# Setup copies dealt out, squares fed to TensorE in pairs, normalisations regrouped, last statistics read from PSUM

### Which function is being tuned?

```python
K = s4_kernel(Lambda, p, q, B, Ct, step, L)          # a state-space kernel of 64 states, L = 4096
y = irfft(rfft(u, 2*L) * rfft(K, 2*L))[..., :L]      # causal convolution along the features
x = layernorm(u + y + D[0] * u)                      # u: (2, 8192, 4096)
base_out = einsum('bsi,oi->bso', x, W) + b           # W: 4096 x 4096
gates = softmax(einsum('bsi,ei->bse', x, Wr))        # 4 experts of rank 8
lora_mix = sum over e of gates * 2 * (x @ A[e].T @ Bm[e].T)
out = layernorm(x + base_out + lora_mix)
```

### Which lines change?

In the setup the eight masked copies stand one or two to a level from `j` = 10 to 16 and behind the level's sum into `Cr`; the two terms on the diagonal are formed in `dgi` at `j` = 9 and added to `band` at `j` = 16. The last product of `Cr` goes to bank 0, for which the main part waits. Six summed squares go to TensorE in three pairs instead of two triples, and parts of `ffn` are reordered around the steps of the chain. ScalarE makes the row of means before squares 4 and 5. Pass 0's results are normalised ten to a block from block 1 on, instead of eight from block 0. In the last block `bn_stats` reads PSUM, a product with `EPS` is formed earlier and enters as the bias of `Ln`, and ScalarE takes `Ln` and `Exp` ahead of its eviction.

```diff
-                    for m in {10: range(4), 12: range(4, 8)}.get(j, ()):
+                    if 13 <= j:
+                        V.wait_ge(pe_N, j - 12)
+                        mark[f"N{j - 12}"] = ch(V.tensor_add(Cr[:, :], Cr[:, :], ps[4][:, 0:257]))
+                    for m in {10: (0, 1), 11: (2,), 12: (3,), 13: (4,), 14: (5,), 15: (6,), 16: (7,)}.get(j, ()):
                         V.wait_ge(d_mask, 16)
                         V.wait_ge(pe_L, m // 4 * 4 + 4)
                         ch(V.copy_predicated(band[:, :], masks[:, m * 128:(m + 1) * 128],
                                              ps[5 + m // 4][:, (m % 4) * 128:(m % 4 + 1) * 128]))
-                    if j == 12:
-                        ch(V.scalar_tensor_tensor(band[:, :], E1, DD, band[:, :], OP.mult, OP.add))
-                        ch(V.tensor_add(band[:, :], band[:, :], E1))
-                    if 13 <= j:
-                        V.wait_ge(pe_N, j - 12)
-                        mark[f"N{j - 12}"] = ch(V.tensor_add(Cr[:, :], Cr[:, :], ps[4][:, 0:257]))
+                    if j == 9:
+                        ch(V.scalar_tensor_tensor(dgi[:, :], E1, DD, E1, OP.mult, OP.add))
+                    elif j == 16:
+                        ch(V.tensor_add(band[:, :], band[:, :], dgi[:, :]))
...
             def stats(p, os, tb):
-                V.wait_ge(a_ev, o_count(p, os, tb))
-                V.bn_stats(bnbuf[:, tb * 48 + os * 6:tb * 48 + os * 6 + 6], scr_of(tb, os)).then_inc(v_bn, 1)
+                if p == 1 and os == 7:
+                    V.wait_ge(pe_o, o_count(p, os, tb))
+                    src = ps[tb][:, :]
+                else:
+                    V.wait_ge(a_ev, o_count(p, os, tb))
+                    src = scr_of(tb, os)
+                V.bn_stats(bnbuf[:, tb * 48 + os * 6:tb * 48 + os * 6 + 6], src).then_inc(v_bn, 1)
...
-                own(V.bn_aggr(bnagg[:, 2 * tb:2 * tb + 2], bnbuf[:, tb * 48:(tb + 1) * 48]), last=False)
-                self_done()
-                V.scalar_tensor_tensor(vcol[:, tb:tb + 1], v1e[:, tb:tb + 1], EPS, bnagg[:, 2 * tb + 1:2 * tb + 2],
-                                       OP.mult, OP.add).then_inc(v_l2, 1)
+                V.bn_aggr(bnagg[:, 2 * tb:2 * tb + 2], bnbuf[:, tb * 48:(tb + 1) * 48]).then_inc(v_l2, 1)
...
+            ahead = (8, 8, 18, 28, 38, 47, 56, 64, 64)
-                    if p == 1 and os < 7:
-                        normalise(0, 8 * os + 8, 8 * os + 16)
+                    if p == 1:
+                        normalise(0, ahead[os], ahead[os + 1])
...
-                S.activation(vcol[:, tb:tb + 1], vcol[:, tb:tb + 1], AF.Ln).then_inc(a_l2, 1)
+                S.activation(rs8[:, tb:tb + 1], bnagg[:, 2 * tb + 1:2 * tb + 2], AF.Ln,
+                             bias=v1p[:, tb:tb + 1]).then_inc(a_l2, 1)
...
-                for i in range(4, 6):
-                    square_x(h1, i)
                 chain_row(h1)
-                for i in range(6, 8):
+                for i in range(4, 7):
                     square_x(h1, i)
                 chain_mean(h1)
-                for i in range(8, NXS):
+                for i in range(7, NXS):
                     square_x(h1, i)
...
+                        if p == 1 and os == 7:
+                            ln2_scal(p, tb)
                         S.copy(scr_of(tb, os), ps[tb][:, :]).then_inc(a_ev, 1)
                         if p == 1 and os == 7:
-                            ln2_scal(p, tb)
                             tail(tb)
...
                 ffn(p, 0, 0, (1, 0))
                 stats(h1, 14)
+                ffn(p, 0, 1, (1,))
                 T.wait_ge(v_r, 32 * (h1 + 1))
                 stats(h1, 15)
+                ffn(p, 0, 1, (0,))
                 ffn(p, 0, 0, (2, 3))
-                ffn(p, 0, 1, first4)
+                ffn(p, 0, 1, (2, 3))
+                ffn(p, 0, 2, (0,))
                 chain_mean(h1)
-                ffn(p, 0, 2, first4)
-                chain_squares(h1, 12, 15)
-                ffn(p, 0, 3, first4)
-                chain_squares(h1, 15, 18)
+                ffn(p, 0, 2, (1, 2, 3))
+                ffn(p, 0, 3, (0, 1))
+                chain_squares(h1, 12, 14)
+                ffn(p, 0, 3, (2, 3))
+                chain_squares(h1, 14, 16)
+                ffn(p, 0, 4, (0, 1))
+                chain_squares(h1, 16, 18)
                 chain_ex(h1)
-                ffn(p, 0, 4, first4)
+                ffn(p, 0, 4, (2, 3))
+                ffn(p, 0, 5, (0,))
                 chain_t1(h1)
-                ffn(p, 0, 5, first4)
+                ffn(p, 0, 5, (1, 2, 3))
                 for itg in range(2):
                     ffn(p, 0, itg, (4, 5, 6))
+                ffn(p, 0, 2, (4, 5))
                 chain_t2(h1)
-                for itg in range(2, 4):
-                    ffn(p, 0, itg, (4, 5, 6))
+                ffn(p, 0, 2, (6,))
+                ffn(p, 0, 3, (4, 5, 6))
```

More of the change, by code:

```diff
@@ L104, in build_nc @@
         bnagg = sb("bnagg", [128, 16], F32)
-        v1e, vcol, rs8, nb8 = (ln2c[:, 8 * i:8 * i + 8] for i in range(4))
+        v1e, v1p, rs8, nb8 = (ln2c[:, 8 * i:8 * i + 8] for i in range(4))
         d_small, d_vc, d_e1, d_e2, d_mask, d_tri, d_ones, d_eyeb, d_onesb, d_cat = (
@@ L283, in vector_setup @@
                 V.wait_ge(pe_N, 6)
-                mark["Nb"] = ch.count(V.tensor_add(Cr[:, 128:257], Cr[:, 128:257], ps[6][:, 0:129]))
+                mark["Nb"] = ch.count(V.tensor_add(Cr[:, 128:257], Cr[:, 128:257], ps[0][:, 0:129]))
                 V.wait_ge(d_tri, 16)
@@ L379, in tensor_setup @@
                 mm(ps[4][:, 0:128], Pm[16][:, :], Cr[:, 0:128]).then_inc(pe_N, 1)
-                mm(ps[6][:, 0:129], Pm[16][:, :], Cr[:, 128:257]).then_inc(pe_N, 1)
+                mm(ps[0][:, 0:129], Pm[16][:, :], Cr[:, 128:257]).then_inc(pe_N, 1)
                 T.wait_ge(v_ssm, mark["Na"])
@@ L495, in chain_var @@
                 V.tensor_sub(v1e[:, 4 * (h % 2):4 * (h % 2) + 4], cv[:, EX4], cv[:, MSQ]).then_inc(v_var, 1)
+                V.wait_ge(v_var, h + 1)
+                own(V.tensor_scalar_mul(v1p[:, 4 * (h % 2):4 * (h % 2) + 4], v1e[:, 4 * (h % 2):4 * (h % 2) + 4], EPS),
+                    last=False)
                 own(V.tensor_mul(grid(at, 0, (37, 4), (1, 37)), grid(cs37, 0, (0, 4), (1, 37)),
@@ L560, in tail @@
                                        OP.mult, OP.mult).then_inc(v_nb, 1)
-                V.wait_ge(a_ev, o_count(1, 7, tb))
                 for q in (0, 2):
@@ L715, in ln2_scal @@
                 S.wait_ge(v_l2, 8 * p + tb + 1)
-                S.activation(vcol[:, tb:tb + 1], vcol[:, tb:tb + 1], AF.Ln).then_inc(a_l2, 1)
+                S.activation(rs8[:, tb:tb + 1], bnagg[:, 2 * tb + 1:2 * tb + 2], AF.Ln,
+                             bias=v1p[:, tb:tb + 1]).then_inc(a_l2, 1)
                 S.wait_ge(a_l2, 16 * p + 2 * tb + 1)
-                S.activation(rs8[:, tb:tb + 1], vcol[:, tb:tb + 1], AF.Exp, scale=-0.5).then_inc(a_l2, 1)
+                S.activation(rs8[:, tb:tb + 1], rs8[:, tb:tb + 1], AF.Exp, scale=-0.5).then_inc(a_l2, 1)
             def tail(tb):
@@ L891, in chain_t1 @@
             def chain_t1(h):
+                T.wait_ge(a_mB, h + 1)
                 T.wait_ge(a_st, 2 * h + 2)
@@ L935, in tensor_main @@
             T.wait_ge(a_ssm, mark["win"])
+            T.wait_ge(v_ssm, mark["Nb"])
             for p in range(2):
```

### What does the profiler show before the change?

The page is one execution under the profiler, slowest core; times in us unless marked ns, Lnnn a source line. Parts: engine busy times, 40 slices in busy tenths (PEclk is TensorE's granted clock), DMA queues, the critical chain, the costliest instruction groups (busy, mean ns, idle before and its releaser), DMA issues.

```text
span 1124.7 us, 14144 instructions; the slowest of 8 cores (1119.8 to 1124.7 us)
## 1 busy us (share of the span) xinstructions
PE 1094.3 (97%) x5088; PEld 506.8 (45%) x5088; DVE 341.4 (30%) x651; ACT 228.6 (20%) x441; POOL 162.6 (14%) x227
## 2 busy tenths in 40 slices
PE   7899999999999999999999999999999999999995
PEld 7544344444444444444443434444444444444442
DVE  4689712020202020201059974303030303030343
ACT  2475401010101010101057540101010101010243
POOL 4146010000000000000054601000000000000000
PEclk9999999999999999999999999999999999999998
DMA  8997057545454545455159706977666666665088
GB/s 139 168 171 131 1 72 113 78 69 79 69 79 70 78 72 77 74 76 77 19 85 171 121 1 144 205 130 138 84 130 94 126 100 118 107 112 97 18 294 287
DMA packets 37027, 120.12 MB, mean 107 GB/s; under 512 B 4864, under 2 KB 5984, under 8 KB 34912
## 3 DMA queue, kind: packets, MB, share of 16 engines
q0 software_dynamic: 22192, 84.82, 50.7%
q1 hardware_dynamic: 14768, 34.41, 9.2%
HBM read 170.47 MB, written 33.55 MB: 181 GB/s over the span
## 4 chain that ended last, share of the span: by engine, by line
PE 94%; DVE 2%; issue 1%; ACT 1%; POOL 1%; DMA 0%; SPq 0%; ACTq 0%; DVEq 0%; POOLq 0%
PE ps L792 91%; PE ps L315 2%; DVE acc L460 1%; POOL acc L1041 1%; ACT sqp L672 0%; DMA e_sb<-E 0%; DVE R L482 0%; DVE band L273 0%; PE ps L901 0%; ACT sqp L653 0%; ACT carry L646 0%; PE ps L894 0%; ACT wr L727 0%; ACT aux L712 0%; ACT scr L782 0%
## 5 line engine op out<-in xcount | busy, mean ns | idle before, releaser
L792 PE MATMUL ps<-wr,R 128*128 128x512 bf16 x3136 | 697.4, 380 | 0.0
L792 PEld LDWEIGHTS ps<-wr,R 128*128 128x128 bf16 x3136 | 307.5, 98 | 371.3 <-issue 4.6
L537 DVE BATCH_NORM_STATS2 bnbuf<-scr 128x6 f32<-128x512 bf16 x128 | 88.2, 693 | 613.6 <-ACT scr L782 613.2
L782 ACT CAST scr<-ps 128x512 bf16<-128x512 f32 x128 | 75.0, 586 | 750.2 <-PE ps L792 750.2
L792 PE MATMUL ps<-R 128*128 128x512 bf16 x960 | 215.4, 379 | 0.0
L792 PEld LDWEIGHTS ps<-R 128*128 128x128 bf16 x960 | 93.9, 98 | 113.3
L1017 POOL DMA_DIRECT2D wr<-w x98 | 52.0, 539 | 576.2 <-PE ps L792 573.9
L1041 POOL TENSOR_TENSOR acc<-acc,sqp 128x512 f32<-128x512 f32 x56 | 73.3, 1308 | 49.3 <-ACT sqp L653 47.7
L552 DVE TENSOR_SCALAR R<-scr,bnagg,ln2c 128x512 f32<-128x512 bf16 x64 | 32.5, 542 | 67.2 <-DMA o<-R 66.3
L792 PE MATMUL ps<-R,band0b 128*128 128x512 bf16 x128 | 48.0, 379 | 1.1 <-DVE R L440 0.9
L792 PE MATMUL ps<-auxb,aux 128*128 128x512 bf16 x120 | 45.5, 379 | 0.0
(11 more groups left out here) (175 smaller groups left out, 398.5 us busy)
## 6 DMA issues: line engine op xcount, KB each, us to landing
wr<-w POOLq DMA_DIRECT2D x98, 512.0 KB, 6.3
R<-u POOLq DMA_DIRECT2D x16, 1024.0 KB, 31.5
o<-R SPq DMA_DIRECT2D x64, 256.0 KB, 7.0
R<-w POOLq DMA_DIRECT2D x30, 512.0 KB, 7.3
o<-R SPq DMA_DIRECT2D x20, 512.0 KB, 5.1
o<-wr SPq DMA_DIRECT2D x12, 512.0 KB, 5.2
masks<-levels SPq DMA_DIRECT2D x1, 512.0 KB, 4.6
auxb<-lora_bias POOLq DMA_DIRECT2D x15, 34.0 KB, 6.8
```

The source lines that it names most:

```text
L537: V.bn_stats(bnbuf[:, tb * 48 + os * 6:tb * 48 + os * 6 + 6], scr_of(tb, os)).then_inc(v_bn, 1)
L782: S.copy(scr_of(tb, os), ps[tb][:, :]).then_inc(a_ev, 1)
L792: return T.matmul(out, lhsT, rhs, start=start, stop=stop)
```

### How long did it take before?

| | before |
|---|---|
| time, median of 3 runs | 1125.37 us (1125.31 to 1125.71) |
| profiled execution, its own time | 1125.8 us |
| its span, slowest core (all: 1119.8 to 1124.7) | 1124.7 us |
| mean granted TensorE clock of the cores | 0.994 to 0.997 |
| busy: PE, DVE, ACT, POOL | 1094.3, 341.4, 228.6, 162.6 us |
| TensorE's listed waits together | 16.5 us |
| main products begin, last one ends | 41.65 us, 1112.36 us |

### What was predicted before the run?

The prediction took TensorE, busy 1094.3 of 1124.7 us, to set the time. Gains of 1.9 + 3.4 + 0.9 + 0.7 = 6.9 us, less a little for new small waits, gave 1118.9 us, range 1116.8 to 1122.0.

### Faster or slower?

Faster: a run takes 0.94% less time than it did.

The changed kernel takes 1114.99 us (median; 1114.82 to 1115.05) against 1125.5 us: ratio 0.9906, 95% interval [0.9887, 0.9925]. That is 10.5 us faster; the prediction was 1118.9 us with a range down to 1116.8. Executions in which the cores of a die ran at a lowered clock, as one of the changed kernel did at 1323.38 us, are left out of all times here.

A forecast was written before the change was run, and what follows sets the result against it.

The forecast's parts named there:

- only waits can give time back: Whole kernel: TensorE, busy 1094.3 of 1124.7 us, can gain only in its waits and before its first or behind its last main product.
- the prediction's sum of 6.9 us: Whole kernel: gains of 1.9 (setup), 3.4 (squares), 0.9 (convolution's last evictions) and 0.7 us (behind the last product).
- all 3.4 us should go: Squares summed on TensorE, both passes: its waits of 1.9 and 1.5 us vanish, as other products now stand before and between pairs.
- the convolution's last evictions: End of the convolution: of 1.9 us of waits about half, 0.9 us, goes through the product moved ahead of the last statistics.
- off TensorE's path, worth nothing: Pass 0's normalisations, regrouped in pass 1: off TensorE's path with 55 us per block, so no gain.
- 1.9 of 2.2 us: Setup: dealing the masked copies out over the levels wins back 1.9 of 2.2 us that TensorE waits for copies of squares.
- The tail: 0.7 us: Behind the last product: eviction (0.59 us) and VectorE addition (0.17 us) leave the chain, part comes back on ScalarE; 0.7 us gained.
- The way to slower: Mean's broadcast one product later delays squares, centring and gates; TensorE waits in both passes, 1128 us; chance of slower 0.02.

### Why the kernel gained more than the sum of its waits

**The main cause.** The change made the kernel 10.5 us faster (1125.5 to 1115.0), and 7.1 us of that is the reordered block with the regrouped normalisations: these two alone took the kernel before from 1125.25 to 1118.17 us. The reordered block is the work between the squares of the first layernorm, which TensorE sums, and the main products around them. In the traces of the slowest cores its gain is 4.0 us of TensorE's waits around the squares (2.0 in each pass) and 3.4 us of half-speed clock (1.7 in each pass) that followed those waits. The rest, read from the traces, is 1.9 us from the setup, 0.8 us from shorter VectorE work in pass 1's first convolution and 0.65 us from the tail, less 0.3 us that was lost ahead of pass 0's transposes.

**The step that failed: only waits can give time back.** The prediction said that TensorE, busy for 1094 of 1125 us, could gain only where it waits or has not begun. A busy TensorE at half its clock loses as well, and the rows of before had it: five cores at a mean granted clock of 0.994 with spans of 1123.3 to 1124.7 us, three at 0.996 or 0.997 with 1119.8 to 1120.2. In slices of 2 us behind the squares the five show 0.50, 1.2 GHz, with 6 or 7 products started where a spared core starts 11. The page's row of the clock in 28 us slices says 9 in each but the last; only the difference between the cores, which have the same work, pointed there. The missing term is 3.4 us on the slowest cores, which alone set the metric; with it the prediction's sum of 6.9 us would have been 10.3, against 10.5 measured.

The cores that had no half-speed stretch, 1119.8 to 1120.2 us before, are at 1113.1 to 1113.9 after, 5.9 to 7.1 less. So for a core whose clock had held the size was right, though its terms were not all.

**What keeps the clock up.** It was not the earlier start. With the setup changed alone the first main product came 1.7 us earlier in the mean of the cores, and all eight cores still ran a stretch at half speed. With the reordered products and the old setup no core did behind the squares.

**Which cores paid.** The old order cost the clock only where the squares stood at a certain place. In the setup of every trace pairs of TensorE's float32 products begin to start 0.22 us apart instead of 0.43, between 25 and 29 us and at another time on each core. Count from there. In the four kernels with the old order (32 cores) the second square of pass 0 that TensorE sums came 97.7 to 98.5 us later on the ten cores that fell to half speed there, and 96.0 to 96.8 or 98.7 to 99.8 us later on the 22 that did not. On all ten the fall itself, by the trace's record of the clock, came 98.99 us later. In the four kernels with the reordered products that square came 96.5 to 99.8 us later, on ten of their 32 cores between 97.7 and 98.5, and no core fell behind the squares in either pass. So what the old order cost a core went with its position, which nobody had chosen, and the reordering spared the clock at every position seen. With the setup changed alone the squares came earlier on this count, 96.0 to 96.7 us on seven cores: these seven were spared in pass 0 and fell in pass 1.

The Trainium skill, "TensorE: Matmul & The Clock Gate", section "What's actually happening", states that the clock gate has two levels, 1.2 and 2.4 GHz, and that the window of the monitor behind it is free-running and does not start anew with a kernel. The traces agree with the first: 0.50 and 1.00, and between them only slices in which the clock changed. The second fits the 98.99 us that the ten cores have in common, but no run here tests it by itself.

**The squares: all 3.4 us should go.** The prediction counted on all of TensorE's listed waits for the squares that it sums, 3.4 us in both passes; 1.9 of them stayed, so this term was too large. The first pair was moved behind two more groups of four products, 1.7 us, but TensorE now also came 0.8 us earlier out of the waits ahead of it, so it gained less on the squares than that. TensorE's instructions before, core 5 (start, us, instruction, idle before it), and then after, core 3:

```profile
125.45 0.38 PE L792 MATMUL ps<-sqd,onesb 128*128 128x512 bf16 x1 [0.94 <-ACT sqd L672]
126.53 0.90 PE L792 MATMUL ps<-sqp,onesb 128*128 128x512 bf16 x2 [0.70 <-ACT sqp L672]
```

```profile
123.96 0.38 PE L799 MATMUL ps<-sqd,onesb 128*128 128x512 bf16 x1 [0.21 <-ACT sqd L679]
125.03 0.38 PE L799 MATMUL ps<-sqp,onesb 128*128 128x512 bf16 x1 [0.70 <-ACT sqp L679]
```

The wait of 0.70 us for the second square is the same before and after, though the first moved: ScalarE makes that square only behind a sum of VectorE, for which it stood 0.45 us on core 3 after:

```profile
124.26 1.15 ACT L679 ACTIVATE sqp<-R 128x512 bf16<-128x512 bf16 x2 [0.45 <-DVE acc L461]
```

With pairs the third square's wait of 0.3 us is gone. Counted by starts, the squares gave about 1.05 us and the convolution's last evictions 0.82 us in each pass (the prediction had 1.7 and 0.45); with 0.15 us at other steps that is the 2.0 us, 4.0 in both passes against 4.3 predicted. Two errors in size nearly cancelled there.

**The normalisations: off TensorE's path, worth nothing.** Wrong in this kernel. With the old grouping put back into the changed kernel it took 1121.9 us, 6.9 more. VectorE adds an identity matrix to one weight tile of every block from block 1 on, and TensorE waits for it; the normalisations of pass 0 stand ahead of that in VectorE's list. In the kernel before VectorE was just in time on the slowest core: there the identity for block 1's tile was done at 719.78 us,

```profile
719.37 0.41 DVE L533 TENSOR_TENSOR R<-R,eyeb 128x512 bf16<-128x512 bf16 x1
```

and TensorE came to that tile at 720.2 us (block 1 began at 713.32, with 32 products of 0.216 us ahead of it). A margin of 0.4 us is no wait in the list. What the squares give TensorE moves it past this limit, and the reordering without the regrouping gained 1.5 us instead of 7.1: TensorE then waited 2.4 to 4.0 us for the identity on seven of eight cores. After, the same addition stands at

```profile
705.08 0.41 DVE L537 TENSOR_TENSOR R<-R,eyeb 128x512 bf16<-128x512 bf16 x1
```

on the slowest core, 4.9 us ahead of its product, since only eight normalisations stand ahead of block 0's statistics, where there were 16.

**The setup: 1.9 of 2.2 us.** The prediction took 1.9 us for dealing the masked copies out over the levels. Right: the first main product began 1.95 us earlier on the slowest cores (41.65 to 39.70 us) and 1.85 in the mean of eight, and the waits for the copies of squares are gone. The 0.3 us lost before the first transposes (65.59 to 65.87) are not the setup's: with the setup changed alone that stretch took 65.6 us as before, with the second layernorm changed alone 65.8 (means of eight). The new product with `EPS` stands in VectorE's chain ahead of these transposes, but that it is the reason was not tried by itself.

**The tail: 0.7 us.** Behind the last product the eviction and VectorE's addition were to leave the chain. Right: 12.0 to 11.3 us in the mean of the cores, 12.36 to 11.51 on the slowest.

**The addition that was counted only in the tail.** The prediction priced VectorE's addition, taken out of the helper `ln2_aggr`, behind the last product alone. `ln2_aggr` also runs eight times among pass 1's convolutions, between VectorE's evictions for which TensorE waits. With one instruction and its hand-over less, a chunk there takes 2.24 instead of 2.38 us. Two chunks before, core 5, then after, core 3:

```profile
595.04 0.59 PE L792 MATMUL ps<-R,win_sb 128*128 128x512 bf16 x2
...
597.42 0.59 PE L792 MATMUL ps<-R,win_sb 128*128 128x512 bf16 x2
```

```profile
589.48 0.59 PE L799 MATMUL ps<-R,win_sb 128*128 128x512 bf16 x2
...
591.72 0.59 PE L799 MATMUL ps<-R,win_sb 128*128 128x512 bf16 x2
```

The gaps of 0.2 us are too small for the list of waits, and the prediction left the 0.8 us out. The cause is this part of the change: the stretch took 65.7 us in every kernel that had it, and 66.5 with the reordered block and the regrouped normalisations but without it.

**The way to slower.** The prediction feared that the squares, the centring and the gates slip until TensorE waits for them. They did not: no wait for the centred rows, the gates or the aux tile appears in the list after.

**What stays open.** Why the clock fell at one place of the squares and not at another, as no run moved the place alone; and whether the pairs by themselves or the reordered products keep the clock up; the two were not tried apart.

### What carries over to other kernels?

Compare cores that do the same work: where their spans differ by some us and their mean clocks by a few thousandths, look for a short stretch at half speed behind TensorE's waits, and count it into what these waits cost, here 1.7 us on top of 2.0. A core without such a stretch may have been spared by its position only. Before a path is made shorter, look at what arrives just in time on the engines beside it: a margin of 0.4 us on VectorE turned 7.1 us of gain into 1.5 where the reordering was tried without the regrouping. When an instruction is taken out of a helper, count every place that calls it.

### What did the runs show of the hardware that was not expected?

The shortfall of a half-speed stretch was 1.70 to 1.72 us in every case, behind the squares and behind the waits for the identity (two in a row on two cores); but with the reordering alone, waits of 2.4 to 3.2 us for the identity were followed by none on five cores, and waits of 2.8 and 4.0 us by one each on two.

The granted clock does not show TensorE's slow start. In slices from 20 to 28 us both cores 5 and 7 of the kernel before have 1.00, yet pairs of float32 products in the setup take 0.43 us from start to start on core 5 until about 28.5 us and 0.22 us on core 7 from about 26.1 us. Core 5, then core 7:

```profile
25.83 0.63 PE L315 MATMUL ps<-Pm,PT 128*128 128x128 f32 x2
26.26 0.64 PE L315 MATMUL ps<-PT,Pm 128*128 128x128 f32 x2
26.68 0.42 PE L315 MATMUL ps<-Cpow,Pm 128*128 128x1 f32 x2
```

```profile
27.27 0.39 PE L315 MATMUL ps<-Pm,PT 128*128 128x128 f32 x2
27.49 0.39 PE L315 MATMUL ps<-PT,Pm 128*128 128x128 f32 x2
27.71 0.39 PE L315 MATMUL ps<-Zpow,PT 128*128 128x128 f32 x2
```

The 2.4 us between the two changes of spacing, at half speed, make the 1.2 us by which these cores' first main products differ (41.65 and 40.45 us). The changed kernel's cores differ too (38.2 to 39.8 us).
